# One LSTM step: a scan for the low state, a split forget gate, and reordered side work

### Which function is being tuned?

```python
def step(carry, xw_t):                       # 256 steps, one after the other
    prev_h, prev_c = carry
    a = xw_t + prev_h @ Wh                   # 8 sequences, hidden size 256
    i = jax.nn.sigmoid(a[:, :H]);     f = jax.nn.sigmoid(a[:, H:2 * H])
    o = jax.nn.sigmoid(a[:, 2 * H:3 * H]);   g = jnp.tanh(a[:, 3 * H:])
    next_c = f * prev_c + i * g
    next_h = o * jnp.tanh(next_c)
    return ((next_h, next_c), next_h)
x = x + lstm(x, cond_1024, Wx, Wh, b)        # x is (8, 256, 256), cond_1024 is h0
ys = y * scale                               # y is cond_1024
d = jax.lax.rsqrt(jnp.einsum('bi,io->bo', ys * ys, weight * weight) + EPS)
x = x + jnp.einsum('bsi,io->bso', x * ys[:, None, :], weight) * d[:, None, :]
```

### Which lines change?

The tiles of the output gate and of tanh(c) of half 1 become two of three interleaved slots of one tile (`state_in`, the first slot zero); the high state of half 1 is the third slot of a tile whose first two hold -1 and 0. One scan, state = in0 * state - in1, then gives 1, o and o*tanh(c) - high. It reads the high state directly, and no longer the full one. The full state of half 1 is made behind it. The forget gate and f*c become two operations each, one for each half. Outside the steps: products with h0 are issued ahead of the transpose of the row maxima; the scaling of the bias moves into step 2; the eight products of the norm go to four steps, two in each; and the tail runs by halves with the transposes of R behind its products.

```diff
+        state_in = [sb(f"state_in{q}", [P, SLOTS * N]) for q in range(2)]
+        H_hi1 = sb("H_hi1", [P, WIN, WIN, N, SLOTS], F16)
+        H_lo1 = sb("H_lo1", [P, WIN, WIN, N, SLOTS], F16)
+        H_hi = [H_hi0[:], H_hi1[..., SLOTS - 1]]
+        H_lo = [H_lo0[:], H_lo1[..., SLOTS - 1]]
...
+        so = [[so0[q][:], slot(state_in[q], 1)] for q in range(2)]
+        tc = [[tc0[q][:], slot(state_in[q], 2)] for q in range(2)]
...
-                nc.scalar.activation(forget[r][:], fo_ps[q][:, 0:KC, s, :], ACT.Sigmoid,
-                                     scale=unscale_reg).then_inc(forget_ready, 1)
+                for h in HALVES:
+                    nc.scalar.activation(forget[r][:, h], fo_ps[q][:, h, s, :], ACT.Sigmoid,
+                                         scale=unscale_reg).then_inc(forget_ready[h], 1)
...
-                dve.wait_ge(forget_ready, t + 1)
-                nc.vector.tensor_tensor(slot(scan_in[r][:, :, 1], 2), forget[r][:], slot(cells[r][:], 2),
-                                        ALU.mult).then_inc(kept_ready, 1)
+                for h in HALVES:
+                    dve.wait_ge(forget_ready[h], t + 1)
+                    nc.vector.tensor_tensor(slot(scan_in[r][:, h, 1], 2), forget[r][:, h], slot(cells[r][:, h], 2),
+                                            ALU.mult).then_inc(kept_ready[h], 1)
...
             def hidden_lo(t, h):
 
                 w = (t + 1) % WIN
+                if h == 1:
+                    dve.wait_ge(hi_made[1], t + 1)
+                    nc.vector.tensor_tensor_scan(H_lo1[:, w, w].rearrange("p s i -> p (s i)"), state_in[t % 2][:],
+                                                 H_hi1[:, w, w].rearrange("p s i -> p (s i)"), 0.0,
+                                                 ALU.mult, ALU.subtract).then_inc(lo_made[1], 1)
+                    return
...
-                for h in HALVES:
-                    hidden_hi(t, h)
-                    hidden(t, h)
-                for h in HALVES:
-                    hidden_lo(t, h)
+                hidden_hi(t, 0)
+                hidden(t, 0)
+                hidden_hi(t, 1)
+                hidden_lo(t, 0)
+                hidden_lo(t, 1)
+                hidden(t, 1)
...
-                    for half in range(KC):
-                        for k in range(KC):
-                            ins = norm_product(half, k)
-                    ins.then_inc(norm_sums, 1)
+                if n == 0 and 3 <= s < 3 + KC * KC:
+                    ins = norm_product((s - 3) // KC, (s - 3) % KC)
+                    if s == 2 + KC * KC:
+                        ins.then_inc(norm_sums, 1)
...
-                        pe.wait_ge(forget_ready, t + 1)
+                        pe.wait_ge(forget_ready[1], t + 1)
...
             turn_x(0)
+            pe.wait_ge(wh_loaded[1], 16)
+            for gate in (I, G, F):
+                from_h0(0, gate, 1)
             pe.wait_ge(row_max_ready, 1)
             nc.tensor.transpose(max_row_ps, row_max[:], ident[:]).then_inc(max_turned, 1)
-            pe.wait_ge(wh_loaded[1], 16)
-            for gate in range(3):
-                from_h0(0, gate, 1)
+            from_h0(0, O, 1)
+            for gate in (I, G):
+                from_h0(1, gate, 1)
...
             for k in range(KC):
-                nc.tensor.transpose(r_ps[:, k * P:(k + 1) * P], R[:, k], ident[:])
-            pe.wait_ge(Z_late, 1)
-            for half in range(2):
-                for k in range(KC):
+                pe.wait_ge(Z_late, k + 1)
+                for half in range(2):
                     ins = nc.tensor.matmul(y_late_ps[half], Z[:, k], w1_sb[:, k, half * P:(half + 1) * P],
                                            start=(k == 0), stop=(k == KC - 1))
...
+            for k in range(KC):
+                ins = nc.tensor.transpose(r_late_ps[:, k * P:(k + 1) * P], R[:, k], ident[:])
+            ins.then_inc(r_late, 1)
```

More of the change, by code:

```diff
@@ L119, in lstm_modulated_residual @@
         forget = [sb(f"forget{q}", [P, KC, N]) for q in range(2)]
[L120 to L125, removed]
+        so0 = [sb(f"so0{q}", [P, N]) for q in range(2)]
+        tc0 = [sb(f"tc0{q}", [P, N]) for q in range(2)]
+        state_in = [sb(f"state_in{q}", [P, SLOTS * N]) for q in range(2)]
+        H_hi0 = sb("H_hi0", [P, WIN, WIN, N], F16)
+        H_lo0 = sb("H_lo0", [P, WIN, WIN, N], F16)
+        H_hi1 = sb("H_hi1", [P, WIN, WIN, N, SLOTS], F16)
+        H_lo1 = sb("H_lo1", [P, WIN, WIN, N, SLOTS], F16)
+        H_hi = [H_hi0[:], H_hi1[..., SLOTS - 1]]
+        H_lo = [H_lo0[:], H_lo1[..., SLOTS - 1]]
         ig_ps = [[pb(f"ig_ps{q}{h}", [P, 4, BT, N]) for h in HALVES] for q in range(2)]
@@ L180, in lstm_modulated_residual @@
         scan_set = sem("scan_set")
+        state_set = sem("state_set")
         ys_rep_ready = sem("ys_rep_ready")
@@ L193, in lstm_modulated_residual @@
         o_summed = [sem(f"o_summed{h}") for h in HALVES]
-        forget_ready = sem("forget_ready")
+        forget_ready = [sem(f"forget_ready{h}") for h in HALVES]
         ig_ready = [sem(f"ig_ready{h}") for h in HALVES]
-        kept_ready = sem("kept_ready")
+        kept_ready = [sem(f"kept_ready{h}") for h in HALVES]
         o1_read = sem("o1_read")
@@ L216, in lstm_modulated_residual @@
         y_late = sem("y_late")
+        r_late = sem("r_late")
         yd_late = sem("yd_late")
         o_late = sem("o_late")
+        r_late_ps = ig_ps[0][1][:, 0:KC].rearrange("p a t s -> p (a t s)")
         y_late_ps = [y_ps[:, 0:P], ig_ps[0][0][:, 0].rearrange("p t s -> p (t s)")]
@@ L293, in side @@
                     nc.scalar.activation(w1_sq[:], w1_sb[:], ACT.Square).then_inc(w1_sq_ready, 1)
+                if n == 0 and s == 2:
+                    act.wait_ge(bias_ready, 1)
+                    nc.scalar.mul(bias_scaled[:], bias_parts[:], scale_w[0:3 * QUAD, :]).then_inc(bias_scaled_ready, 1)
                 if n == 1 and s == 3:
@@ L315, in step @@
                     act.wait_ge(o_summed[h], t)
-                    ins = nc.scalar.activation(so[r][:, h], o_at(q, h)[:, s, :], ACT.Sigmoid, scale=unscale_reg)
+                    ins = nc.scalar.activation(so[r][h], o_at(q, h)[:, s, :], ACT.Sigmoid, scale=unscale_reg)
                     if h == 1:
@@ L319, in step @@
                     act.wait_ge(c_ready[h], t + 1)
-                    nc.scalar.activation(tc[r][h][:], slot(cells[1 - r][:, h], 2), ACT.Tanh,
+                    nc.scalar.activation(tc[r][h], slot(cells[1 - r][:, h], 2), ACT.Tanh,
                                          scale=0.5).then_inc(tc_ready[h], 1)
@@ L341, in _ @@
             nc.scalar.mul(wh_hi[:, :, 0:HID], wh_sb[:, :, 0:HID], scale_i[:]).then_inc(i_hi_ready, 1)
-            act.wait_ge(bias_ready, 1)
-            nc.scalar.mul(bias_scaled[:], bias_parts[:], scale_w[0:3 * QUAD, :]).then_inc(bias_scaled_ready, 1)
             unscale_reg = ctx.enter_context(act.register("unscale_reg"))
@@ L347, in _ @@
             act.wait_ge(first_f_summed, 1)
-            nc.scalar.activation(forget[0][:], fo_ps[0][:, 0:KC, 0, :], ACT.Sigmoid).then_inc(forget_ready, 1)
+            for h in HALVES:
+                nc.scalar.activation(forget[0][:, h], fo_ps[0][:, h, 0, :], ACT.Sigmoid).then_inc(forget_ready[h], 1)
             rescale(fo_ps[0][:, 0:KC]).then_inc(f_rescaled, 1)
@@ L357, in _ @@
             act.wait_ge(first_o_summed, 1)
+            act.wait_ge(state_set, 2)
             for h in HALVES:
-                ins = nc.scalar.activation(so[0][:, h], o_at(0, h)[:, 0, :], ACT.Sigmoid)
+                ins = nc.scalar.activation(so[0][h], o_at(0, h)[:, 0, :], ACT.Sigmoid)
             ins.then_inc(o1_read, 1)
@@ L362, in _ @@
                 act.wait_ge(c_ready[h], 1)
-                nc.scalar.activation(tc[0][h][:], slot(cells[1][:, h], 2), ACT.Tanh, scale=0.5).then_inc(tc_ready[h], 1)
+                nc.scalar.activation(tc[0][h], slot(cells[1][:, h], 2), ACT.Tanh, scale=0.5).then_inc(tc_ready[h], 1)
             rescale(fo_ps[0][:, KC:KC + 1])
@@ L380, in _ @@
                 nc.vector.memset(cells[0][:, h], 0.0).then_inc(c0_ready, 1)
-                for part in (H_hi, H_lo):
-                    nc.vector.memset(part[h][:].rearrange("p w t s -> p (w t s)").bitcast(I32), 0).then_inc(c0_ready, 1)
+                if h == 0:
+                    for part in (H_hi0, H_lo0):
+                        nc.vector.memset(part[:].rearrange("p w t s -> p (w t s)").bitcast(I32), 0).then_inc(c0_ready, 1)
+            for q in range(2):
+                nc.vector.memset(state_in[q][:], 0.0).then_inc(state_set, 1)
+            for part in (H_hi1, H_lo1):
+                nc.vector.memset(part[:], 0.0).then_inc(state_set, 1)
+            dve.wait_ge(state_set, 3)
+            nc.vector.memset(H_hi1[..., 0], -1.0).then_inc(state_set, 1)
             for q in range(2):
@@ L435, in _ @@
             split_lo(0, i_cols, scale_i)
-            dve.wait_ge(c0_ready, 3 * KC)
+            dve.wait_ge(c0_ready, 2 + KC)
```

(84 more changed lines are left out.)

### What does the profiler show before the change?

One profiled execution on the slowest core, in us unless ns is written; L12 is line 12 of the kernel. 1 busy time (PEld: TensorE's weight loads), 2 busy tenths in 40 slices (PEclk: granted clock), 3 DMA queues, 4 the chain that ended last, 5 costly groups with the idle time before them and its releaser, 6 DMA issues.

```text
span 497.6 us, 31115 instructions
## 1 busy us (share of the span) xinstructions
PE 474.6 (95%) x13145; PEld 426.8 (86%) x13145; DVE 352.2 (71%) x2481; ACT 267.6 (54%) x1869; POOL 7.3 (1%) x19
## 2 busy tenths in 40 slices
PE   8999999999999999999999999999999999999996
PEld 5888988989888898988989888898988889888774
DVE  6577777776777767777676777767777776777775
ACT  3555555565555556555555655655555565555553
POOL 5000000000000000000000000000000000000000
PEclk9789999999999999999999999999999999999999
DMA  6000000000000000000010000000000000000000
GB/s 223 14 3 5 5 24 5 5 24 5 26 4 4 25 5 24 4 26 3 5 26 5 24 5 15 14 5 26 3 25 5 3 25 5 13 5 14 4 5 24
DMA packets 5660, 8.57 MB, mean 17 GB/s; under 512 B 624, under 2 KB 5008, under 8 KB 5520
## 3 DMA queue, kind: packets, MB, share of 16 engines
q1 hardware_dynamic: 5360, 6.44, 4.4%
q10 hardware_dynamic: 160, 0.14, 0.1%
HBM read 4.48 MB, written 2.10 MB: 13 GB/s over the span
## 4 chain that ended last, share of the span: by engine, by line
PE 73%; ACT 16%; DVE 7%; issue 3%; DVEq 0%
PE ig_ps L762 29%; PE fo_ps L762 22%; ACT scan_in L312 6%; DVE H_hi L458 6%; ACT so L316 5%; PE fo_ps L681 5%; PE ig_ps L767 5%; ACT tc L320 5%; PE fo_ps L767 3%; PE side_ps L696 3%; PE ig_ps L681 2%; PE side_ps L661 1%; PE side_ps L700 1%; PE side_ps L856 1%; DVE chunk_max L404 0%
## 5 line engine op out<-in xcount | busy, mean ns | idle before, releaser
L762 PE MATMUL ig_ps<-H_hi,wh_lo 128*128 128x32 f16 x2550 | 237.4, 176 | 0.0
L762 PE MATMUL ig_ps<-H_hi,wh_hi 128*128 128x32 f16 x2550 | 237.2, 176 | 0.0
L762 PE MATMUL fo_ps<-H_hi,wh_hi 128*128 128x32 f16 x1530 | 174.0, 181 | 16.8 <-DVE H_hi L458 2.5
L762 PE MATMUL fo_ps<-H_hi,wh_lo 128*128 128x32 f16 x1530 | 166.9, 176 | 0.0
L762 PEld LDWEIGHTS fo_ps<-H_hi,wh_hi 128*128 128x128 f16 x1530 | 108.9, 96 | 60.3 <-DVE H_hi L458 51.7
L762 PEld LDWEIGHTS ig_ps<-H_hi,wh_hi 128*128 128x128 f16 x2550 | 155.3, 96 | 0.0
L762 PEld LDWEIGHTS ig_ps<-H_hi,wh_lo 128*128 128x128 f16 x2550 | 155.3, 96 | 0.0
L308 ACT ACTIVATE forget<-fo_ps 128x16 f32<-128x16 f32 x255 | 46.9, 184 | 187.5 <-PE fo_ps L767 187.5
L762 PE MATMUL ig_ps<-H_lo,wh_hi 128*128 128x32 f16 x1275 | 147.8, 176 | 0.0
L767 PE MATMUL ig_ps<-H_lo,wh_hi 128*128 128x8 f16 x1275 | 139.9, 166 | 0.0
L442 DVE TENSOR_TENSOR scan_in<-forget,cells 128x16 f32<-128x16 f32 x256 | 47.0, 184 | 103.6 <-ACT forget L308 103.1
(11 more groups left out here) (119 smaller groups left out, 604.2 us busy)
## 6 DMA issues: line engine op xcount, KB each, us to landing
out_dram<-o_sb SPq DMA_DIRECT2D x16, 128.0 KB, 2.3
x_in<-in_x_dram SPq DMA_DIRECT2D x15, 128.0 KB, 2.8
wh_sb<-in_L_cond_Wh_dram SPq DMA_DIRECT2D x2, 512.0 KB, 4.6
wx_sb<-in_L_cond_Wx_dram SPq DMA_DIRECT2D x2, 512.0 KB, 5.8
w_sb<-in_L_cond_weight_dram SPq DMA_DIRECT2D x1, 256.0 KB, 6.4
x_in<-in_x_dram ACTq DMA_DIRECT2D x1, 128.0 KB, 5.1
bias_rows<-in_L_cond_b_dram SPq DMA_DIRECT2D x3, 4.0 KB
cond_sb<-in_cond_dram ACTq DMA_DIRECT2D x1, 8.0 KB
```

What stands on the lines that cost most here:

```text
L762: return nc.tensor.matmul(to[:, window, :], w[:, k, cols], part[k][:, s % WIN], start=False, stop=True, skip_group_check=True)
```

### How fast was the old version?

| what | value |
|---|---|
| median of three executions | 498.53 us |
| the profiled execution's own time, its span | 499.44 us, 497.6 us |
| mean granted TensorE clock | 0.989 of full speed |
| TensorE matmul, weight load busy | 474.6 us, 426.8 us |
| VectorE, ScalarE busy | 352.2 us, 267.6 us |
| chain of work that ended last | PE 73%, ACT 16%, DVE 7% |
| one step: start of the high state of half 0, and of the next | 486.38 us, 488.23 us |
| that step: output gate of half 0 starts on ScalarE | 487.88 us |
| that step: scan of the cell of half 0 starts on VectorE | 487.74 us |
| tail: the two transposes of R ahead of the last products | 0.41 us |

### What was expected?

It took some 255 rounds of one 1.85 us loop, from high state through gates to tanh(c), as the time; minus 2.0 us outside plus 1.3 inside gave minus 0.7, so 497.8 us, range 493.0 to 502.0.

### What happened to the run time?

The edit cost 0.78% of the run time.

The changed kernel takes 502.67 us (median of 7 executions, 502.44 to 505.11) against 499.8 us for the kernel before in the same comparison (7 executions, 498.2 to 499.95): ratio 1.0078, 95% interval 1.006 to 1.0097. By the ratio it is slower by about 3.9 us. The two medians lie only 2.9 us apart: the kernel before moves between some 498.5 and 499.9 us from execution to execution (mean granted TensorE clock about 0.995 and 0.989). The span of the changed kernel's profiled execution is 501.0 us, against 497.6.

The account below looks back on a forecast made before the run.

Parts of the forecast that it names:

- the balance of the loop: Inside the loop: about 0.02 us gained against a later forget gate leaves a round 0.005 us longer, plus 1.3 us over 255.
- The slack of the output gate: In each round, tanh(c) comes 0.10 us behind the output gate and waits for the cell's scan: about 0.03 us to spare.
- The products: Output gate's products in each round: start 0.06 us later through the split forget gate, 0.04 after the gain.
- the earlier start of the forget gate: In each round, the scan for half 1's low state ends some 0.03 us earlier; TensorE's stream binds, gaining about 0.02 us.
- The work outside the loop: Start, norm and tail outside the loop: together minus 2.0 us.
- The start: Before the loop: three products with h0, 0.22 us each, fill a wait, minus 0.7 us.
- The tail: After the loop: the tail by halves, with 0.41 us of transposes off its chain, saves 0.5 us.
- The norm: Norm's products held one step for 1.71 us; spread over four steps, part goes into idle time, minus 0.8 us.
- The path named for the other side: Strongest slower case: split forget gate delays every round 0.03 us, adding 7.5 us: 504.0 us; slower by over 0.3%: chance 0.30.

### Why was the prediction wrong?

The main cause of the slower kernel is the forget gate in two operations on ScalarE. With the gate and f\*c put back into one operation each, and everything else as changed, the kernel took 493.82 us, 0.9912 of the kernel before, where the changed kernel takes 502.67 us and 1.0078; with the gate alone in one operation and f\*c still in two the ratio was 0.991 too. In the rounds it is 1.873 against 1.840 us, and 33 ns over 254 rounds are 8.4 us.

How it costs, in medians of the trace: two operations of 8 columns end 245 ns after the first one starts, one of 16 ends after 183. The output gate's products wait for the end and start at 1219 ns of the round against 1159. The output gate follows at 1562 against 1501. tanh(c) follows at 1635 against 1595, since the first 22 ns go into slack: it stood 95 ns behind the output gate, waiting for the cell, and ScalarE can start it 73 ns behind. That these products set the round was shown without any added operation: made to start 195 ns later in the kernel with one gate operation, they lengthened the round by 156 ns. The chain that ended last says the same: TensorE has 88 to 89% of it in the three kernels whose products start late (the changed one, the split put alone into the kernel before, and the one with the products held back), and 72 to 73% in the five others.

What was right: that the output gate's products wait for the forget gate, that the split ends 0.06 us later (62 ns), that they would start 0.04 us later than before (47), and that the output gate has slack.

What failed is the balance of the loop, "a round is left 0.005 us longer", 1.3 us in all. It is 18 ns, 4.6 us. The chain of waits was right; the balance is a small difference of larger terms, and three things in it were off:

- The slack of the output gate was put at 0.03 us and is 22 ns.
- The products were put 0.04 us later and come 47 ns later, since the forget gate starts 15 ns sooner and not 0.02 us, and the split costs 62 ns and not 0.06 us.
- The sum itself: 0.04 less 0.03 is 0.01 us a round, some 2.5 us, and not 0.005.

Measured, 47 ns less 22 leave 25 that reach tanh(c), and 18 reach the round, because tanh(c) itself takes 206 ns instead of 213. The timeline gives starts to 0.01 us, and I had taken a difference of a few such ns-sized terms from single rounds.

Beside these sizes one cause was named wrongly: the earlier start of the forget gate was credited to the scan for the low state. With the split alone in the kernel before, the forget gate starts at 918 ns, as in the changed kernel with the scan. The split delays half 0 and not half 1: the high state of half 1 follows that of half 0 after 167 ns instead of 192, and its low state ends at 612 ns instead of 635, early enough however it is made. Without the split the scan is worth its time: 493.82 against 497.47 us for the kernel with the reordered outside work alone, rounds of 1.840 against 1.857. The two parts of the change do not add.

The work outside the loop was put at minus 2.0 us and is minus 1.1: alone it took 497.47 us against 498.55, ratio 0.9981. The start gave its 0.67 us. The tail, put at 0.5, gave 0.22: in the changed kernel the last product on the chain to the end is finished 0.49 us sooner after the last full state of half 0, but then all four of VectorE's closing operations stand behind it, where one of them ran beside the products before, and 0.28 us are lost again. The norm was put at 0.8 out of a step held for 1.71 us. That row stands in a stretch in which TensorE was granted half its clock, as the busy time by stretch of the kernel before shows (us, then busy us of PE, PEld, DVE, ACT, POOL with counts, granted clock, DMA share, GB/s):

```profile
21.96:23.67 1.71, 1.71 (x9) 1.71 (x9) 0.80 (x7) 0.38 (x4) 0.00 (x0) 0.50 0.05 10
```

At full clock, in the kernel with the split alone, the same eight products took 0.90 us and their step 2.51 us against 1.87, so spreading them gives back 0.64 us at most in such an execution. A step of 2.15 us that the forecast did not have takes some 0.3 us back.

The spans of the two profiled executions differ by 3.4 us. The median round makes 4.6 of them, and single long rounds, nine of 1.95 to 2.21 us among rounds 33 to 240 of the changed kernel, 1.6 more. The start takes 0.7 off, the first 33 rounds 1.9 (there the kernel before had its half clock), the end 0.2. The long rounds were in no term, and for most of them the cause stays open.

The path named for the other side, a split that delays every round, is what came, at 18 ns instead of the 30 feared; the two reasons given for it, an output gate without slack or a scan that is no sooner, are not what the traces show: the slack was 22 ns, the scan of the cell of half 0 starts 20 ns sooner (1349 against 1369), and the low state of half 1 ends 50 ns sooner (585 against 635).

What stays open: how much of the 33 ns would come back if the output gate's products did not wait for the forget gate, in another PSUM bank. That was not tried. The run with one more ScalarE operation that nobody reads, at the same place, took 1.0052 of the kernel before (1.869 us a round): it held the gates of half 0 until 1097 ns of the round (1020 without it), and so the scan of the cell until 1382 (1353), which is another way than the changed kernel's, whose scan starts at 1349. An operation there is not free even without the wait.

The Trainium skill's table in "VectorE: DVE Perf Modes", section "The TRN2 errata — SBUF-src ops pay a fixed extra latency per instruction", has ScalarE at 172 cycles plus one an element from PSUM and 224 plus one from SBUF, at 1.2 GHz. An estimate by that table is 150 or 157 ns for 8 or 16 columns from PSUM. The trace agrees in kind, with 177 and 172 ns for the two halves of the split gate and 183 ns for the whole: half the columns is nearly the whole duration. For 8 columns from SBUF the estimate by the table is 193 ns, and the added sigmoid that nobody reads took 200, tanh(c) 206 to 213.

### What carries over to other kernels?

Half the columns can cost nearly the whole time (172 to 177 ns for 8 here, 183 for 16), so splitting a small operation by halves helps only if somebody starts on the first half; count who waits for the second. When two paths tie within some tens of ns, work in medians over all rounds and not in one round's rounded starts, and take the gains of parts of a change as exclusive until a trace shows that they add. Before a row is used as a price, read the granted clock of its stretch.

### What did the runs show of the hardware?

- When TensorE waited for two semaphores of ScalarE in a row, and the second came later, its product started 136 ns after that signal (1354 against 1218 ns of the round); with the one wait for the forget gate it started 48 ns after it (1159 against 1111). In each of these 208 rounds the trace with two waits has a semaphore instruction of TensorE's of 51 ns, at 1247 ns, ahead of the product's weight load at 1323; with one wait there is none at this place. No run isolates how much of the 88 ns it makes. The Trainium skill's "Perfetto Trace Analysis", section "Identifying Dependency Chains", says that an instruction that waits on several engines may have semaphore instructions with the additional waits put ahead of it. The trace has one although both waits are on ScalarE.
- ScalarE started the next small operation 73 ns after one that read PSUM (the two halves of the gate; output gate to tanh(c)), but 98 ns after the sigmoid that read SBUF (durations 172 to 177 and 200 ns).
- In the profiled execution of the kernel before the granted clock was 0.50 (the 1.2 GHz level) from 19.2 to 29.3 us; in the six us ahead of it, at 1.00, TensorE's matmuls were busy for 4.95 us. The changed kernel's trace shows 1.00 over its first 50 us, and 0.50 later, from 378.5 to 381.8 us.
